# Decoder layer: sums of squares of the cross-attention norm taken in the feed-forward stage instead of the cross-attention loop

**Profiler page.** One profiled execution on the slowest core, in us unless ns is written; L12 is line 12 of the kernel. 1 busy time (PEld: TensorE's weight loads), 2 busy tenths in 40 slices (PEclk: granted clock), 3 DMA queues, 4 the chain that ended last, 5 costly groups with the idle time before them and its releaser, 6 DMA issues. The chain is left out here.

```text
span 1121.7 us, 24292 instructions
## 1 busy us (share of the span) xinstructions
PE 1069.0 (95%) x8672; PEld 793.0 (71%) x8672; DVE 681.7 (61%) x1358; ACT 554.8 (49%) x1147; POOL 427.5 (38%) x412
## 2 busy tenths in 40 slices
PE   5999999999997879999999999999799999999996
PEld 5578678668665657777777777777577777777774
DVE  3553553553555758888888888888635444443533
ACT  4423423423434656777777776776234343434332
POOL 4412412412414435555555555554222222222222
PEclk9999999999998889999999999999899999999999
DMA  7221021021020452222111122210000000000001
GB/s 231 52 56 37 19 56 37 19 56 37 19 47 13 111 188 48 57 63 47 47 47 47 47 48 62 49 47 10 1 1 1 19 19 19 0 19 19 19 1 38
DMA packets 47609, 49.12 MB, mean 44 GB/s; under 512 B 21728, under 2 KB 31712, under 8 KB 47584
## 3 DMA queue, kind: packets, MB, share of 16 engines
q1 hardware_dynamic: 47584, 48.78, 16.7%
HBM read 31.99 MB, written 4.19 MB: 32 GB/s over the span
## 5 line engine op out<-in xcount | busy, mean ns | idle before, releaser
L712 POOL TENSOR_TENSOR e<-e,q_inv 128x512 f32<-128x512 f32 x128 | 131.0, 1045 | 83.8 <-DVE q_inv L876 81.5
L1258 POOL TENSOR_TENSOR h_lo<-h,h_hi 128x256 f16<-128x256 f32 x112 | 75.1, 671 | 222.5 <-ACT h_hi L1291 221.7
L219 POOL TENSOR_TENSOR prob<-prob,neg_max 128x512 f32<-128x512 f32 x64 | 66.5, 1043 | 225.9 <-DVE neg_max L378 225.9
L1379 DVE TENSOR_TENSOR h<-ps_c,gate 128x256 f32<-128x256 f32 x112 | 47.1, 421 | 160.8 <-ACT gate L1287 160.5
L1287 ACT ACTIVATE gate<-ps_c 128x256 f32<-128x256 f32 x112 | 43.0, 384 | 190.8 <-PE ps_c L1452 190.7
L1066 PEld LDWEIGHTS ps_b<-ident,e 128*128 128x128 f32 x1024 | 120.9, 142 | 21.7 <-POOL e L712 1.9
L1066 PE MATMUL ps_b<-ident,e 128*128 128x128 f32 x1024 | 134.6, 275 | 1.4 <-POOL e L712 1.3
L1452 PE MATMUL ps_c<-x2T_hi,wg 128*128 128x256 f16 x448 | 104.9, 274 | 3.3 <-DVEq L1321 3.3
L1452 PE MATMUL ps_c<-x2T_lo,wg 128*128 128x256 f16 x448 | 104.8, 274 | 0.0
L1452 PE MATMUL ps_c<-x2T_hi,wu 128*128 128x256 f16 x448 | 104.7, 274 | 0.0
L1452 PE MATMUL ps_c<-x2T_lo,wu 128*128 128x256 f16 x448 | 104.6, 274 | 0.0
(11 more groups left out here) (171 smaller groups left out, 2451.4 us busy)
## 6 DMA issues: line engine op xcount, KB each, us to landing
c_raw<-in_ctx SPq DMA_DIRECT2D x32, 256.0 KB, 3.9
x_raw<-y SPq DMA_DIRECT2D x64, 128.0 KB, 2.3
xT<-in_xT SPq DMA_DIRECT2D x8, 512.0 KB, 3.5
xb<-in_x SPq DMA_DIRECT2D x8, 512.0 KB, 3.5
k_diag<-kT SPq DMA_DIRECT2D x64, 64.0 KB, 2.4
ctxT<-in_ctxT SPq DMA_DIRECT2D x32, 128.0 KB, 2.4
out<-result SPq DMA_DIRECT2D x8, 512.0 KB, 2.8
wg<-in_wgT SPq DMA_DIRECT2D x1, 1792.0 KB, 8.0
```

What stands on the lines that cost most here:

```text
L219: pool.tensor_tensor(scores, scores, neg_max[:, s % 4, :].unsqueeze(2).broadcast_to([P, HC, L]), ALU.add).then_inc(shift_done, 1)
L712: pool.tensor_tensor(es, es, q_inv[:, n, b, :].unsqueeze(2).broadcast_to([P, XH, HW]), ALU.mult)\
L1258: pool.tensor_tensor(h_lo[:, f, :], h[:, f % 2, :], h_hi[:, f, :], ALU.subtract).then_inc(h_ready, 1)
```

**Timings so far.**

| what | value |
|---|---|
| measured time, median of three runs | 1120.21 us (1119.4 to 1122.18) |
| the profiled execution's own span | 1121.7 us, mean granted clock 0.984 |
| busy over the span | PE 1069.0 us (95%), DVE 681.7, ACT 554.8, POOL 427.5 |
| one iteration of the cross loop, 521.17 to 547.18 us | 26.01 us: PE 26.01, DVE 22.40, ACT 19.03, POOL 13.98, clock 1.00 |
| end of the cross stage, 783.50 to 807.00 us | 23.50 us: PE 15.75, DVE 18.21, ACT 8.41, POOL 5.89, clock 0.83 |
| feed-forward, 857.00 to 907.00 us | 50.00 us: PE 50.00, DVE 23.84, ACT 21.06, POOL 13.19, clock 1.00 |

**Task.**

```python
# x: (32, 64, 512) f32, ctx: (32, 64, 512) f32
x = layernorm(x + self_attention(x))
# cross attention over channels (64 channels, 512 positions, 8 heads of 64)
qh = softmax(Wq @ x_b, over each head's 64) * SCALE
kh = softmax(Wk @ ctx_b, over positions)
out = Wo @ (heads of (kh @ vh^T) mixed with qh) + bo
norm = maximum(sqrt(sum(out * out, axis=channels)), 1e-12)   # one per batch and position
x = layernorm(x + out / norm * g * sqrt(64))
h = silu(x @ W_gate.T) * (x @ W_up.T)                       # 512 -> 1792
x = layernorm(x + h @ W_down.T)
```

**Patch.** The sums of squares leave the cross loop, apart from those of the first two pairs, which are squared in one GpSimd operation in the last iteration and summed (`first_sums`) in the tail. In the feed-forward, GpSimd squares two pairs of a later pass, ScalarE and GpSimd split the squares into a rounded high part and a low part, and TensorE multiplies each part by a 128x128 matrix of ones for each batch, which leaves the sums spread over all partitions of a batch. ScalarE takes the root of the whole bank, GpSimd floors it, and VectorE inverts it in four quarters of 128 columns. This runs two passes ahead, for pass 1 at the start of the stage. `down_product` now trails the gate and up products by three steps, the two adds of the first pass come later in it, and `keep` and `finish` move by one step.

```diff
-                        squares(i - 1)
+                    if last:
+                        first_squares()
                     if not last:
-                        if not first:
-                            pool.wait_ge(sq_ready, i)
                         split_ctx(i + 1)
                         pool.wait_ge(c_ready, i + 2)
                     for n in range(3):
                         for b in range(2):
                             divide(i, n, b)
 
-                def squares(i):
-                    pool.wait_ge(y_ready, i + 1)
-                    ys = out_y[:, bass.ds(i, 1), :]
-                    pool.tensor_tensor(square[:, :].unsqueeze(1), ys, ys, ALU.mult).then_inc(sq_ready, 1)
+                def first_squares():
+
+                    pool.wait_ge(y_ready, 3)
+                    pool.tensor_tensor(square[:, :, :], out_y[:, 0:2, :], out_y[:, 0:2, :], ALU.mult)\
+                        .then_inc(sq_ready, 1)
...
-                act.activation(r_norm[:, :], sumsq[:, 0:2 * 2 * DC], ACT.Sqrt).then_inc(r_norm_ready, 1)
+                act.wait_ge(r_sums_ready, 1)
+                act.activation(r_norm[:, :], r_sums[:, :], ACT.Sqrt).then_inc(r_norm_ready, 1)
...
-                def copy_sumsq(i):
-                    dve.wait_ge(sumsq_done, i + 1)
-                    dve.tensor_scalar(sumsq[:, bass.ds(i * 8, 8)], Y[:, 0:8], 1e-24, None, ALU.max)\
-                       .then_inc(sumsq_ready, 1)
+                def first_rows_sums():
+                    dve.wait_ge(sumsq_done, 1)
+                    dve.tensor_scalar(r_sums[:, :], ps[:, 0, 0:2 * 2 * DC], 1e-24, None, ALU.max)\
+                       .then_inc(r_sums_ready, 1)
...
-                    if not first:
-                        copy_sumsq(i - 1)
...
                 sum_q(PAIRS - 1, 3)
+                first_rows_sums()
                 copy_q(PAIRS - 1, 2)
...
-                def sum_squares(i):
-                    pe.wait_ge(sq_ready, i + 1)
-                    for n in range(DC):
-                        ins = pe.matmul(Y[:, 2 * n:2 * n + 2], square[:, P * n:P * n + P], half_ones[:, :],
-                                        start=True, stop=True)
+                def first_sums():
+
+                    pe.wait_ge(sq_ready, 1)
+                    pe.wait_ge(exp_done, 16 * PAIRS + 2)
+                    for p in range(2):
+                        for n in range(DC):
+                            k = 2 * DC * p + 2 * n
+                            ins = pe.matmul(ps[:, 0, k:k + 2], square[:, p, P * n:P * n + P], half_ones[:, :],
+                                            start=True, stop=True)
                     ins.then_inc(sumsq_done, 1)
...
-                    if not first:
-                        sum_squares(i - 1)
...
                 transpose_q(PAIRS - 1, 1)
+                first_sums()
                 transpose_q(PAIRS - 1, 2)
...
-                sum_squares(PAIRS - 1)
...
-        norm, inv_norm = sb("norm", [P, PAIRS * 8]), sb("inv_norm", [P, PAIRS * 8])
         eps = sb("f_eps", [P, 1])
-        inv_wide = sb("inv_wide", [P, 2, DC, 2, L])
+        batch_ones, batch_ones_r = sb("batch_ones", [P, P]), sb("batch_ones_r", [P, P], F32R)
+        sq, sq_hi, sq_lo = sb("sq", [P, 2, D]), sb("sq_hi", [P, 2, D], F32R), sb("sq_lo", [P, 2, D], F32R)
+        inv_wide = sb("inv_wide", [P, 2, D])
...
+        def norm_bank(p):
+            return ps[:, 4 + 3 * p, :]
...
-                def widen(t):
-                    pool.wait_ge(norm_done, 2 * t + 1)
+                def square(t, p):
+
+                    pair = cross_y[:, bass.ds(2 * t + p, 1), :]
+                    pool.tensor_tensor(sq[:, p:p + 1, :], pair, pair, ALU.mult).then_inc(sq_ready, 1)
+
+                def square_low(t, p):
+                    pool.wait_ge(sqhi_ready, 2 * t + p + 1)
+                    pool.tensor_tensor(sq_lo[:, p, :], sq[:, p, :], sq_hi[:, p, :].bitcast(F32), ALU.subtract)\
+                        .then_inc(sqlo_ready, 1)
+
+                def floor(t, p):
+                    pool.wait_ge(norm_ready, 2 * t + p + 1)
                     pool.sem_inc(waited, 1)
-                    for p in range(2):
-                        pool.tensor_copy(inv_wide[:, p, :, :, :].rearrange("p n b c -> p (n b) c"),
-                                         inv_norm[:, bass.ds(16 * t + 8 * p, 8)].unsqueeze(2).broadcast_to([P, 8, L]))\
-                            .then_inc(wide_ready, 1)
+                    pool.tensor_scalar(inv_wide[:, p, :], inv_wide[:, p, :], 1e-12, None, ALU.max)\
+                        .then_inc(floor_ready, 1)
 
                 def low(t, f):
                     pool.wait_ge(hhi_done, FC * t + f + 1)
                     pool.tensor_tensor(h_lo[:, f, :], h[:, f % 2, :], h_hi[:, f, :], ALU.subtract).then_inc(h_ready, 1)
 
-                pool.wait_ge(inv_ready, 1)
-
-                def iteration(t, last):
-                    if not last:
-                        widen(t + 1)
+                pool.memset(batch_ones[:, :], 0.0).then_inc(ones_ready, 1)
+                for b in range(2):
+                    pool.wait_ge(ones_ready, b + 1)
+                    pool.memset(batch_ones[L * b:L * b + L, L * b:L * b + L], 1.0).then_inc(ones_ready, 1)
+                pool.wait_ge(ones_ready, 3)
+                pool.wait_ge(sq_ready, 2)
+                for p in range(2):
+                    square(1, p)
+                for p in range(2):
+                    square_low(1, p)
+                for p in range(2):
+                    floor(1, p)
+
+                def iteration(t, ahead):
                     for f in range(FC):
                         low(t, f)
-
-                with pool.Fori(0, NT - 1) as t:
+                        if ahead and f < 2:
+                            square(t + 2, f)
+                        if ahead and f in (2, 3):
+                            square_low(t + 2, f - 2)
+                        if ahead and f in (5, 6):
+                            floor(t + 2, f - 5)
+
+                iteration(0, True)
+                with pool.Fori(1, NT - 2) as t:
+                    iteration(t, True)
+                for t in range(NT - 2, NT):
                     iteration(t, False)
-                iteration(NT - 1, True)
...
-                act.activation(norm[:, :], sumsq[:, :], ACT.Sqrt).then_inc(norm_ready, 1)
+                def square_high(t, p):
+                    act.wait_ge(sq_ready, 2 * t + p + 1)
+                    act.wait_ge(sums_done, 2 * t + p - 1)
+                    act.activation(sq_hi[:, p, :], sq[:, p, :], ACT.Copy).then_inc(sqhi_ready, 1)
+
+                def norms(t, p):
+
+                    act.wait_ge(sums_done, 2 * t + p + 1)
+                    act.wait_ge(scaled_done, 2 * t + p - 1)
+                    act.activation(inv_wide[:, p, :], norm_bank(p), ACT.Sqrt).then_inc(norm_ready, 1)
...
+                act.wait_ge(ones_ready, 3)
+                act.activation(batch_ones_r[:, :], batch_ones[:, :], ACT.Copy).then_inc(ones_rounded, 1)
+                for p in range(2):
+                    square_high(1, p)
+                for p in range(2):
+                    norms(1, p)
                 act.wait_ge(consts_ready, 2)
 
-                def iteration(t, last):
+                def iteration(t, ahead, last):
                     for f in range(FC):
-                        if f == 6:
-                            roots(t + 2)
                         silu(t, f)
                         if f >= 1:
                             h_high(t, f - 1)
+                        if ahead and f in (2, 3):
+                            square_high(t + 2, f - 2)
+                        if f == 5:
+                            if ahead:
+                                for p in range(2):
+                                    norms(t + 2, p)
+                            roots(t + 2)
                     if not last:
                         high(t + 1, 0)
                     h_high(t, FC - 1)
                     if not last:
                         high(t + 1, 1)
 
-                with act.Fori(0, NT - 1) as t:
-                    iteration(t, False)
-                iteration(NT - 1, True)
+                iteration(0, True, False)
+                with act.Fori(1, NT - 2) as t:
+                    iteration(t, True, False)
+                iteration(NT - 2, False, False)
+                iteration(NT - 1, False, True)
...
+                def invert(t, p, quarters):
+
+                    dve.wait_ge(floor_ready, 2 * t + p + 1)
+                    for n in quarters:
+                        part = inv_wide[:, p, P * n:P * n + P]
+                        ins = dve.reciprocal(part, part)
+                    if DC - 1 in quarters:
+                        ins.then_inc(inv_ready, 1)
 
                 def add(t, p):
 
                     pair = bass.ds(2 * t + p, 1)
-                    dve.wait_ge(norm_done, 2 * t + p + 2)
```

(116 more changed lines are left out.)

**Outcome.** New time over old: 1.0024, so close to no change.

The kernel with the change takes 1124.32 us (median of 14 runs, 1122.69 to 1126.57), the kernel before 1121.49 us over 14 runs beside it; the ratio is 1.0024, 95% interval 1.0015 to 1.0032. The profiled execution of the kernel after took 1123.92 us, with a span of 1122.0 us.

The account below looks back on a forecast made before the run. The prediction took TensorE to bound the cross-attention loop and the feed-forward: 1120.2 - 12 (loop) + 1 (norm products) + 3 (feed-forward start) = 1112 us. Its range was 1107 to 1118 us for 8 in 10.

Parts of the forecast that it names:

- The gain in the cross-attention loop: Cross-attention loop: eight sums-of-squares matmul records leave each of fifteen iterations, up to 13.7 us; 0.8 us each taken, 12 us in all.
- The end of the cross stage: Tail of the cross stage: sixteen matmul records enter and eight leave, about zero.
- The start of the feed-forward: First silu waits for squares, norm products, roots and table load, 2 to 4 us later; with first-pass extras, 3 us charged.
- The price of the norm products on TensorE: Feed-forward: two products per half pass, 0.5 us a pair, replace transposes of 0.43 us; under 1.5 us over seven passes.
- The step that failed: Feed-forward: squares, splits, floors, reciprocals go to half-idle GpSimd, ScalarE and VectorE; two gate and up buffers hide them.
- The way to the other side that was named: Feed-forward: square roots or reciprocals hold TensorE 1.5 us in each of eight passes, start 5 us late: 1132 us; slower 0.05.

**Why the prediction was wrong.**

The prediction was 1112 us, faster by some 8 us than the 1120.2 us before; the kernel became 2.8 us slower.

- **The gain in the cross-attention loop: nearly right.** Taking eight small products out of each iteration was put at 0.8 us, 12 us in all. An iteration went from 26.01 to 25.30 us, and the loop ended 10.1 us earlier. The end of the cross stage, put at about zero, gave 2.4 us more: VectorE had waited there 1.80 us for the last sums of squares, which are gone.
- **The start of the feed-forward: right in size, in part by luck.** It was charged 3 us for the chain of squares, norm products and roots ahead of the first silu. The first silu came 2.5 us later behind the first gate product than before, and of the 12.53 us that the stage began earlier, 10.06 us were left after its first pass. But TensorE was idle for only 1.35 us of these 2.47 us; for 1.12 us it was busy for longer, as this pass carries the norm products of two later passes.
- **The price of the norm products on TensorE: right.** It was put at under 1.5 us for all passes. Without its wait a pass of the change takes 38.64 us (40.49 less 1.85), against 38.38 us in the kernel before: 0.26 us a pass, 1.3 us in five. The 1.1 us more in the first pass are about made up by pass 6, which has neither norm products nor transposes and takes 1.2 us less.
- **The step that failed** was that the squares, splits, floors and reciprocals go to engines that are "half idle there" and that two buffers of gate and up hide them. The share of busy time was read as a mean over 50 us (GpSimd 13.19 us of 50), and the buffers cover the gating only. The norm products have no buffer: they wait for one chain on GpSimd at the start of each pass, three low parts of h, two squares and the low part of a square. TensorE also comes to this place early: the down products start a step later and the transposes of the norms are gone, by an estimate from their rows 1.7 us (0.87 us for a down product and two times 0.43 for the transposes). TensorE waited 1.85 us in each of five passes for the low part of the squares.
- **The main cause of the outcome** is this wait. With both norm products moved behind the down product of step 5 (a pass has 14 steps of gate and up products), and all else as in the change, the kernel took 1110.98 us, 13.3 us less than with the change and 1.0% less than before it (ratio 0.9898, 0.9872 to 0.9925). That this is only 1.0 us from the time predicted is in part luck: the loop gave 2 us less than the sum had, and the end of the cross stage 2.4 us that it didn't have.
- **Why GpSimd was late:** the sum of the plain lengths of its chain (three times 0.67, two times 1.04 and 1.27 us, 5.4 us) would have met TensorE with 0.2 us to wait. The chain took 7.0 us (880.72 to 887.74 us in one pass), as four of its operations ran beside VectorE's two adds: h_lo took 1.20 and 1.11 us instead of 0.67, a square 1.48 instead of 1.04, a low part 1.71 instead of 1.27. The first add now reads the inverted norms from SBUF instead of PSUM. The second read two SBUF tensors before too, with GpSimd idle beside it; the change put the square and the low part there, 0.44 us longer each. When both adds were made to read one operand from PSUM, all of these had their plain lengths, the wait fell to 0.2 us and the kernel took 1113.61 us. The Trainium skill has this rule in "SBUF — State Buffer", section "Who interferes with whom": a VectorE instruction with two SBUF inputs contends with a GpSimd instruction that reads SBUF, as its second input comes through a read interface that the two engines share. The traces agree: 1.20 us beside two SBUF operands, 0.67 us beside one.
- **The way to the other side that was named** was wide square roots ahead of the silu, or reciprocals ahead of the gating. The reciprocals were not it: without them in passes 2 to 7 the kernel took 1125.52 us and the pass stayed at 40.49 us. The square roots were in place when the norm products were moved (1110.98 us), with no wait of TensorE left in these passes. The loss in passes was named with the wrong wait.
- **The ledger:** 12.53 us ahead at the start of the stage, less 2.47 in the first pass, less 12.22 in passes 1 to 5 (five waits of 1.85 us make 9.3, a fall of the clock 1.7, the price of the norm products 1.3), plus 1.89 in the last two (1.16 in pass 6, and 0.73 in pass 7, where TensorE before had waited 0.7 us once for a low part of h). So the two profiled executions differ by 0.3 us, while the medians differ by 2.8 us: the profiled execution of the kernel before, with a span of 1121.7 us, took about 1123.6 us by the 1.8 to 2.0 us between span and time in the other runs, some 2 us above its median of 1121.49 us.

**What to carry to other kernels.**

Work moved to an engine that is half idle on average is free only if its result is ready where the bottleneck engine asks for it: write down the chain of that engine from the last event that it waits for to the product that needs it, in order and with lengths, and put the product behind it; here moving two products behind step 5 was worth 13 us. When an operand of VectorE moves from PSUM to SBUF, or GpSimd gets work beside a VectorE operation that reads two SBUF tensors, price the operations of GpSimd there at their lengths under contention.

**What the runs showed of the hardware that was not expected.**

A wait of 1.85 us may cost more than itself. In one of the five passes of the kernel after, TensorE's granted clock fell right behind the wait, which ended at 928.36 us (windows view):

```profile
927.00:929.00 2.00, 0.64 (x3) 0.37 (x4) 1.58 (x7) 0.23 (x1) 2.00 (x3) 0.98 0.00 0
929.00:931.00 2.00, 2.00 (x7) 0.84 (x7) 0.00 (x0) 0.00 (x0) 1.09 (x1) 0.50 0.00 0
931.00:933.00 2.00, 2.00 (x14) 1.51 (x13) 0.00 (x0) 0.00 (x0) 0.00 (x0) 0.67 0.00 0
933.00:935.00 2.00, 2.00 (x14) 1.20 (x12) 0.42 (x1) 1.56 (x3) 0.67 (x1) 1.00 0.00 0
```

A granted clock of 0.50 is 1.2 GHz, and the down products that follow took 0.63 us instead of 0.38. That pass took 42.17 us, 1.68 us more than its neighbours, which had the same wait and kept the full clock. With the reciprocals left out, which kept the wait, two of the five passes show the same fall. So 3 of 10 passes with the wait have it, and none of the 15 in the traces without it (the kernel before, the norm products moved, the adds reading PSUM, where 0.2 us of it is left). Over the executions beside these traces the mean granted clock had a median of 0.982 with the wait (24 of them) and 0.985 without it (21). This links the wait to the fall; no run tests it by itself.

GpSimd's floor, one operation with a single input of 128x512, took 1.49 us (median), longer than its two-input square of the same size at 1.04 us, and than the copy that it replaced, 0.615 us (mean). In passes 1 to 5 it was not on the path: a pass went back to 38.35 us with it in place.

At the end of the cross stage before, VectorE's normalising of 128x512 from SBUF to SBUF, with one tensor for its input, took 1.27 us beside GpSimd's last square, itself 1.22 us instead of 1.04; after, with GpSimd idle there, two such operations took 1.00 us together. So an operation with one SBUF tensor was held up too; no run tests this by itself.
